# Attention filler, modulation weights, merges and gated products reordered in an adaptive-norm transformer layer

### Which function is being tuned?

```python
mod = (_silu(L0_c) @ L0_wmod).reshape(L0_c.shape[0], 6, 1, -1)
sa, ca, ga, sb, cb, gb = (mod[:, 0], mod[:, 1], mod[:, 2], mod[:, 3], mod[:, 4], mod[:, 5])
h = _layernorm(x, axis=-1) * (1 + ca) + sa
x = x + ga * attn(h)          # ga, gb are kept at 0.25 or more in size
h = _layernorm(x, axis=-1) * (1 + cb) + sb
x = x + gb * ffn(h)           # ffn: w_linear of gelu(h @ w0) * (h @ w1)

# attn, for each head, with blocks of 64 tokens:
p_cmp = softmax(where(cmp_mask, q @ k_cmp, -1e30)) * cmp_mask.any(-1)
imp = p_cmp + 2.0 * cur_blk
sel = top_k(imp, 8)           # the blocks that o_slc may look at
o_slc = softmax(where(slc_mask, s_full, -1e30)) @ v
o_swa = softmax(where(swa_mask, s_full, -1e30)) @ v   # 64 tokens back
o = o_cmp * g_cmp + o_slc * g_slc + o_swa * g_swa
```

### What does the change do?

- The M slot of a head moves from the eighth place of the head's list to the third, and OT from the fifth to behind the last W slot. That W slot gets three shares of filler, every other slot one.
- The modulation weights of head h + 1 are issued in stage h, before the values' weights; those of head 0 ahead of all stages.
- The merge loses its first operation, an addition of `afx` to the denominators. Row 64 of `T` now holds 1e-30 and row 64 of `vcx` holds ones in the denominators' columns, so that TensorE adds the floor; `vcx` is evacuated in 64 partitions.
- The block means of k are summed in four parts, one behind each window.
- `up(0)` waits for each norm tile of the first half by itself. The norm tiles of the first half are spread a little wider, and their first wait stands one residual later.
- The gated products of units 0 and 1 stand behind norm tiles 3 and 11 of the second half, and ScalarE's shifts of that half are split around its first two GELUs.

The declaration and the load of `afx` are left out of the diff.

```diff
@@ -17,6 +17,7 @@
 MASKPRE = -2048.0
 BIG = 1.0e9
 EPS = 1e-5
+FLOOR = 1e-30
 NP_RING = 5
 LAG = 2
 NE = 22
@@ -65,9 +66,6 @@
     gen = np.concatenate([B1, B2, B1, B2], 1)
     c["swab"] = np.stack([first, gen], 1).reshape(128, 1024).astype(BF)
     c["tri"] = (tk <= tq).astype(np.float32).astype(BF)
-    af = np.zeros((128, 8, 3), np.float32)
-    af[:, :, 2] = (own < 63).astype(np.float32).reshape(8, 128).T
-    c["afx"] = af.reshape(128, 24)
     return c
 
 
@@ -166,13 +164,13 @@
     pre = [Slot("VC", 0), Slot("C", 0), Slot("T", 0)]
     stages = []
     for h in range(16):
-        q = [_w_slot(h, 0), _w_slot(h, 2),
+        q = [_w_slot(h, 0), _w_slot(h, 2), Slot("M", h),
              _s_slot(h, [(0, 0, 4, 0)]), _s_slot(h, [(8, 0, 4, 0)])]
+        q += [_s_slot(h, [(1, 1, 3, 0), (3, 3, 1, 384)]), _s_slot(h, [(9, 1, 3, 0), (11, 3, 1, 384)]),
+              _s_slot(h, [(2, 2, 2, 0), (10, 2, 2, 256)]),
+              _w_slot(h, 4), _w_slot(h, 6)]
         if h > 0:
             q.append(Slot("OT", h - 1))
-        q += [_s_slot(h, [(1, 1, 3, 0), (3, 3, 1, 384)]), _s_slot(h, [(9, 1, 3, 0), (11, 3, 1, 384)]),
-              _s_slot(h, [(2, 2, 2, 0), (10, 2, 2, 256)]), Slot("M", h),
-              _w_slot(h, 4), _w_slot(h, 6)]
         for i in range(4):
             q += [_s_slot(h, [(i, 4, 4, 0)]), _s_slot(h, [(8 + i, 4, 4, 0)])]
         if h < 15:
@@ -216,9 +214,10 @@
                 el = el[:-2]
             if h == 14:
                 el = el[:[s.kind for s in el].index("C") - 1]
+            share = [3 if s.kind == "W" and s.js[0] == 6 else 1 for s in el]
             for k, s in enumerate(el):
-                s.f0 = (units * k // len(el)) // 2 * 2
-                s.f1 = (units * (k + 1) // len(el)) // 2 * 2 if k + 1 < len(el) else units
+                s.f0 = units * sum(share[:k]) // sum(share) // 2 * 2
+                s.f1 = units * sum(share[:k + 1]) // sum(share) // 2 * 2
                 s.done = [STAGE_WINS[h][u // 32] for u in range(s.f0, s.f1) if u % 32 == 31]
     return pre, stages, last
 
@@ -490,12 +487,13 @@
                 e.dma_start(out=wm[:, i % 8], in_=wmod[8 + k, :, 2 * part:2 * part + 2, :]
                             ).then_inc(S[f"wm_{i % 8}"], 16)
 
+        mod_load(0)
         for h in range(16):
             if h < 15:
                 kq_load(2 * h + 3)
+                mod_load(h + 1)
             if h % 2 == 0 and h < 14:
                 v_load(h // 2 + 1)
-            mod_load(h)
             if h < 14:
                 kq_load(2 * h + 4)
         e.wait_ge(S["win_ps"], len(WINS))
@@ -807,6 +805,8 @@
             for pr in range(2):
                 bank = pb[2 * (u % 2) + pr]
                 for dc in range(16):
+                    if u == 0 and pr == 0:
+                        e.wait_ge(S["h2_a"], dc + 1)
                     if u == 4 and pr == 0:
                         e.wait_ge(S["h2_b"], dc + 1)
                     mm = e.matmul(bank[:], wu_sb[:, hc % 4, pr, dc, :], h2[:, dc, hf * 512:(hf + 1) * 512],
@@ -831,7 +831,6 @@
             mm.then_inc(S["dn_ps"], 1)
 
         e.wait_ge(S["x2_rdy"], NWO - 2)
-        e.wait_ge(S["h2_a"], 16)
         for g in range(4):
             for u in range(32 * g, 32 * g + 32):
                 up(u)
@@ -922,7 +921,7 @@
                 e.wait_ge(S["vc_ps"], p + 1)
                 if NE * 2 * (p - 1) > 0:
                     e.wait_ge(S["pv"], NE * 2 * (p - 1))
-                e.activation(vcx[:, p % 2, :], b[:, 0:260], AF.Copy).then_inc(S["vc_done"], 1)
+                e.activation(vcx[0:64, p % 2, :], b[0:64, 0:260], AF.Copy).then_inc(S["vc_done"], 1)
             elif s.kind == "OT":
                 e.wait_ge(S["ot_ps"], s.h + 1)
                 e.activation(oT[:, s.h, :], b[:].bitcast(BF16), AF.Copy).then_inc(S["ot_done"], 1)
@@ -969,9 +968,8 @@
                          ).then_inc(S["h2_b"], 1)
 
         for u in range(128):
-            if u == 1:
-                for dc in range(16):
-                    shift2(dc)
+            for dc in ((0, 1, 2, 3), range(4, 12), range(12, 16))[u] if u < 3 else ():
+                shift2(dc)
             e.wait_ge(S["up_ps"], u + 1)
             if u - 1 > 0:
                 e.wait_ge(S["act_rdy"], u - 1)
@@ -1036,16 +1034,19 @@
             dst = (kr if kind == "K" else qr)[:, h % 2, w * 512:(w + 1) * 512]
             ci(e.tensor_tensor(dst, raw[:, i % 2, :], swp[:, i % 2, :], ALU.add))
             e.engine_nop().then_inc(S["rope"], 1)
-            if kind == "K" and w == 3:
-                kmean(h)
-
-        def kmean(h):
-            cw(e)
-            if h - 1 > 0:
-                e.wait_ge(S["c_ps"], h - 1)
-            ci(e.reduce_sum(kcf, kr[:, h % 2, :].rearrange("p (b t) -> p b t", t=64), axis=AX.X))
-            cw(e)
-            e.tensor_copy(kcmp[:, h % 2, :], kcf).then_inc(S["kc_done"], 1)
+            if kind == "K":
+                kmean(h, w)
+
+        def kmean(h, w):
+            cw(e)
+            if w == 0:
+                if h > 1:
+                    e.wait_ge(S["c_ps"], h - 1)
+            ci(e.reduce_sum(kcf[:, 8 * w:8 * w + 8],
+                            kr[:, h % 2, w * 512:(w + 1) * 512].rearrange("p (b t) -> p b t", t=64), axis=AX.X))
+            if w == 3:
+                cw(e)
+                e.tensor_copy(kcmp[:, h % 2, :], kcf).then_inc(S["kc_done"], 1)
 
         for k in range(4):
             cast(k)
@@ -1070,7 +1071,11 @@
         e.wait_ge(S["mod_ps"], 32)
         ones_ap = v_sb.rearrange("p a t (b n) -> p (a t) b n", b=2)[:, :, :, 128:130]
         e.memset(ones_ap, 1.0)
-        e.memset(T[64:128], 0.0)
+        ci(e.memset(T[64:128], 0.0))
+        ci(e.memset(vcx[64:128], 0.0))
+        cw(e)
+        e.memset(T[64:65], FLOOR)
+        e.memset(vcx.rearrange("p a (b n) -> p (a b) n", b=2)[64:65, :, 128:130], 1.0)
         e.memset(sel[:, :, 64:128], 0.0)
         e.engine_nop().then_inc(S["ones_v"], 1)
         for wi in range(4):
@@ -1126,10 +1131,8 @@
                 e.wait_ge(S["g_rdy"], 1)
             ob = obk(j)
             den = ob[:, 0:390].rearrange("p (a b) -> p a b", b=130)[:, :, 128]
-            dn, rc, cf = (dsc[:, i % 2, 4 * k:4 * k + 3] for k in range(3))
-            ci(e.tensor_tensor(dn, den, afx[:, 3 * j:3 * j + 3], ALU.add))
-            cw(e)
-            ci(e.reciprocal(rc, dn))
+            rc, cf = (dsc[:, i % 2, 4 * k:4 * k + 3] for k in range(2))
+            ci(e.reciprocal(rc, den))
             cw(e)
             ci(e.tensor_tensor(cf, rc, gat[:, j * 48 + 3 * h:j * 48 + 3 * h + 3], ALU.mult))
             cw(e)
@@ -1238,6 +1241,14 @@
             else:
                 e.tensor_tensor(t, t, rstd2, ALU.mult).then_inc(S["h2_n"], 1)
 
+        def gated(u):
+            hc, hf = UNITS[u]
+            e.wait_ge(S["gel"], u + 1)
+            if u % 32 == 0 and u > 0:
+                e.wait_ge(S["dn_ps"], u)
+            e.tensor_tensor(act[:, hc % 16, hf * 512:(hf + 1) * 512], gel_sb[:, u % 2, :],
+                            pb[2 * (u % 2) + 1][:], ALU.mult).then_inc(S["act_rdy"], 1)
+
         for i in range(16):
             residual(i)
         done = 0
@@ -1245,9 +1256,10 @@
             residual(i)
             if i == 17:
                 moments2(0)
+            if i == 18:
                 e.wait_ge(S["rstd2"], 1)
                 e.wait_ge(S["x2_rdy"], 16)
-            while 18 <= i and done < min(16, (i - 17) * 16 // 13 + 1):
+            while 18 <= i and done < min(16, (i - 17) * 15 // 13 + 1):
                 norm2(0, done)
                 done += 1
         moments2(1)
@@ -1255,6 +1267,8 @@
         e.wait_ge(S["x2_rdy"], NWO)
         for dc in range(16):
             norm2(1, dc)
+            if dc in (3, 11):
+                gated(dc // 8)
 
         def dn_out(i):
             l, hf = i // 2, i % 2
@@ -1266,13 +1280,8 @@
 
         for g in range(4):
             for u in range(32 * g, 32 * g + 32):
-                hc, hf = UNITS[u]
-                e.wait_ge(S["gel"], u + 1)
-                if u == 32 * g:
-                    if 32 * g > 0:
-                        e.wait_ge(S["dn_ps"], 32 * g)
-                e.tensor_tensor(act[:, hc % 16, hf * 512:(hf + 1) * 512], gel_sb[:, u % 2, :],
-                                pb[2 * (u % 2) + 1][:], ALU.mult).then_inc(S["act_rdy"], 1)
+                if u >= 2:
+                    gated(u)
             for i in range(32 * g, 32 * g + 32):
                 dn_out(i)
 
```

More of the change, by code:

```diff
@@ L270, in build_nc @@
     tri_c = din("tri", (128, 128), BF16)
-    afx_c = din("afx", (128, 24))
     outT = nc.dram_tensor("outT", [D, OT], F32, kind="ExternalOutput").ap()
@@ L317, in build_nc @@
     banda = sbt("banda_sb", [128, 158], BF16)
-    afx = sbt("afx_sb", [128, 24], F32)
     modv = sbt("modv", [128, 96], F32)
@@ L412, in build_nc @@
     first_c = [(cT_sb[:], cT), (ones[:], ones_c), (identf[:], identf_c)]
-    late_c = [(ident[:], ident_c), (tri[:], tri_c), (banda[:], banda_c), (afx[:], afx_c),
```

(1 more changed line is left out.)

### Where does the old version spend its time?

The page is one execution under the profiler, slowest core; times in us unless marked ns, Lnnn a source line. Parts: engine busy times, 40 slices in busy tenths (PEclk is TensorE's granted clock), DMA queues, the critical chain, the costliest instruction groups (busy, mean ns, idle before and its releaser), DMA issues.

```text
span 2654.0 us, 37203 instructions; the slowest of 8 cores (2643.0 to 2654.0 us)
## 1 busy us (share of the span) xinstructions
PE 2414.2 (91%) x13714; PEld 1265.8 (48%) x13956; DVE 818.6 (31%) x1990; ACT 595.9 (22%) x955; POOL 268.3 (10%) x415
## 2 busy tenths in 40 slices
PE   4366999999999999979689999999999999999999
PEld 1124565565666666644234444444444444444444
DVE  2426444454444445444721112011120111201112
ACT  2013444444544545431210000000000000000000
POOL 1100100001010001026500000000000000000000
PEclk8568999999999999989899999999999999999999
DMA  9962615334161533392334426344263442634445
GB/s 214 162 140 74 107 26 87 64 57 84 30 104 19 94 65 60 61 194 68 57 64 80 80 48 111 64 80 80 48 111 64 80 80 48 111 64 80 80 90 132
DMA packets 58639, 223.04 MB, mean 84 GB/s; under 512 B 7264, under 2 KB 7776, under 8 KB 47200
## 3 DMA queue, kind: packets, MB, share of 16 engines
q0 software_dynamic: 49680, 184.77, 40.9%
q1 hardware_dynamic: 8784, 35.88, 3.9%
HBM read 396.98 MB, written 8.39 MB: 153 GB/s over the span
## 4 chain that ended last, share of the span: by engine, by line
PE 76%; DVE 11%; DMA 6%; issue 5%; ACT 1%; DVEq 1%; POOL 0%; SPq 0%; ACTq 0%; POOLq 0%
PE pb L812 33%; PE pb L829 17%; PE pb L598 8%; PE pb L605 7%; DMA ARENA<-wmod 4%; PE pb L773 2%; DMA ARENA<-xw 2%; PE pb L665 2%; PE pb L700 2%; PE pb L730 2%; PE pb L663 2%; DVE ARENA L1137 1%; DVE ARENA L1139 1%; DVE ARENA L1231 1%; DVE ARENA L1005 1%
## 5 line engine op out<-in xcount | busy, mean ns | idle before, releaser
L812 PE MATMUL pb<-ARENA 128*128 128x512 bf16 x4014 | 885.2, 380 | 32.1 <-DVE ARENA L1274 16.2
L812 PEld LDWEIGHTS pb<-ARENA 128*128 128x128 bf16 x4096 | 401.6, 98 | 515.0 <-issue 34.8
L829 PE MATMUL pb<-ARENA 128*128 128x512 bf16 x2007 | 440.5, 379 | 2.2
L605 PE MATMUL pb<-ARENA 128*128 128x512 bf16 x1482 | 369.8, 387 | 13.7 <-DVE ARENA L1013 10.3
L1274 DVE TENSOR_TENSOR ARENA<-ARENA,pb 128x512 bf16<-128x512 bf16 x128 | 88.0, 688 | 788.3 <-ACT ARENA L978 788.3
L978 ACT ACTIVATE ARENA<-pb 128x512 bf16<-128x512 f32 x128 | 76.5, 598 | 1128.2 <-PE pb L812 1128.2
L829 PEld LDWEIGHTS pb<-ARENA 128*128 128x128 bf16 x2048 | 200.4, 98 | 241.6
L913 ACT ACTIVATE ARENA<-pb 128x512 bf16<-128x512 f32 x352 | 209.5, 597 | 327.0 <-PE pb L665 223.0
L598 PE MATMUL pb<-ARENA 128*128 128x256 bf16 x2048 | 247.1, 273 | 0.0
L605 PEld LDWEIGHTS pb<-ARENA 128*128 128x128 bf16 x1536 | 148.0, 99 | 170.0 <-issue 24.2
L598 PEld LDWEIGHTS pb<-ARENA 128*128 128x128 bf16 x2048 | 197.5, 98 | 39.3
(11 more groups left out here) (117 smaller groups left out, 1619.5 us busy)
## 6 DMA issues: line engine op xcount, KB each, us to landing
ARENA<-wu POOLq DMA_DIRECT2D x64, 1024.0 KB, 8.4
ARENA<-wmod POOLq DMA_DIRECT2D x128, 256.0 KB, 13.1
ARENA<-wl POOLq DMA_DIRECT2D x64, 512.0 KB, 6.6
ARENA<-wmod POOLq DMA_DIRECT2D x32, 512.0 KB, 22.4
ARENA<-xw SPq DMA_DIRECT2D x16, 1024.0 KB, 15.8
ARENA<-wk POOLq DMA_DIRECT2D x16, 512.0 KB, 19.4
ARENA<-wq POOLq DMA_DIRECT2D x16, 512.0 KB, 6.2
ARENA<-wv POOLq DMA_DIRECT2D x8, 1024.0 KB, 10.4
```

The lines of the kernel that those rows point to most:

```text
L605: mm = e.matmul(pjb(wi)[:], wqk_sb[:, (2 * h + (kind == "Q")) % 3, dc, :], hT[:, dc, w * 512:(w + 1) * 512], start=(dc == 0), stop=(dc == 15))
L812: mm = e.matmul(bank[:], wu_sb[:, hc % 4, pr, dc, :], h2[:, dc, hf * 512:(hf + 1) * 512], start=(dc == 0), stop=(dc == 15))
L829: mm = e.matmul(pb[4 + i % 4][:], wl_sb[:, l % 4, hl, :], act[:, hl, hf * 512:(hf + 1) * 512], start=(hl == 0), stop=(hl == 15))
```

### How fast was the old version?

| | |
|---|---|
| time, median of three runs | 2654.59 us |
| profiled execution: its time, its span | 2655.6 us, 2654.0 us |
| TensorE products, busy | 2414.2 us (91%) |
| TensorE weight loads, busy | 1265.8 us (48%) |
| VectorE / ScalarE / GpSimd, busy | 818.6 / 595.9 / 268.3 us |
| 280 to 1130 us (attention), TensorE busy, granted clock | 798.64 us, 1.00 |
| 1130 to 1180 us (the last head), TensorE busy, granted clock | 34.12 us, 0.83 |
| 1280 to 1340 us (second norm), TensorE busy, granted clock | 30.62 us, 0.74 |
| 1340 to 2654 us (gated feed-forward), TensorE busy, granted clock | 1303.77 us, 1.00 |
| the operation on VectorE that adds `afx`, between 600 and 1300 us | 84 times, 155 ns |

### What happened to the run time?

New time over old: 0.976, so faster.

The kernel after took 2590.66 us against 2654.59 us: a ratio of 0.976, with a 95% interval of 0.9731 to 0.9788. In some executions the cores of a die show a lower clock and the kernel takes longer; such runs (here 2658.78 and 2881.87 us of the first three, and 3015.69 us of two later ones) are left out of every comparison, which leaves 2590.66 and 2591.48 us.

The account below looks back on a forecast made before the run. TensorE was taken to bound the kernel, busy 91% of the span. From 2654.6 us, 28 us for attention and 14 us for the transition came off and 3 us were added: 2615.6, say 2617 us, range 2600 to 2638 us.

Parts of the forecast that it names:

- What bounds the kernel, and where: Whole kernel: TensorE, busy 91% of the span, is the bound, so the change can win only its idle stretches.
- Attention, 28 us forecast: Attention stages: some 32 of 42.4 us of waits for merges go, about 4 us return as new waits.
- The short merge: Attention stages: each merge on VectorE loses one short operation; no time of its own was given.
- New waits, 4 us forecast: Attention: about 4 us come back because the modulation slot's own bank is wanted again two short slots later.
- The modulation slot as the cover of the first pair of banks: Attention: this slot, 3.40 us of products needing no output bank, runs just before the first values of a head.
- The cover of tiles 4 to 7: Attention: transposes and a triple share of projections stand ahead of the second pair of banks, where a 1.51 us wait shows.
- Second norm and first units, 14 us forecast: Between output projection and gated layer: 4 us, 9 us and 1 us of returned clock, together 14 us won.
- The first unit's start behind single norm tiles: Before the gated layer: the first 16 products of unit 0 no longer follow the last norm tile, 4 us won.
- The two gated products between norm tiles: Second norm: units 2 and 3 run inside the 16.2 us wait; small waits for norm tiles remain, 9 us won.
- Start, 3 us of loss forecast: Start: 2 MB of modulation weights load beside the third x window, where TensorE waits for casts; 3 us added.
- The forecast way to a slower kernel: Start and attention: x windows 15 us late, exponentials uncovered 0.15 us in 352 slots (53 us); about 2680 us.

### Why the prediction missed its size

The main cause of the gain: products and transposes that need no output bank now run where TensorE used to stand for VectorE's merges. The new order alone (of the slots, the filler shares and the loads) brought 34.2 us (2652.0 to 2617.8 us), and taking it out of the finished kernel gave back 36 us (2590.7 to 2626.8 us), more than half of the 63.9 us. Both halves of the order are needed. The waits for merges went mostly by the transposes of the last head, moved behind the last W slot: on core 7 the first value product of tile 7 waited 24.0 us for merges in heads 0 to 14 before, 20.5 us with everything but the order, 4.3 us with the transposes moved and even shares, and none after. The early modulation slot, with its loads a stage ahead, keeps TensorE from waiting for weights in their place: with this slot and its loads put back the waits for merges stayed away, but the stretch took 841.8 us, against 816.2 us after and 845.5 us with the whole order put back. (The stretch runs from the C slot of head 0 to that of head 15 and took 857.8 us before.) The rest of the 63.9 us is the merge without its addition of `afx`, which overlaps with the order, and the second norm with the first gated units. The time waited for a merge fell from 42.3 to 4.3 us with the order alone, and to 3.2 us in the whole kernel (medians over the cores).

- **What bounds the kernel, and where.** Right. The gain came from TensorE's idle stretches: 46.5 us in the attention stage (41.6 to the last head, 4.9 in it), 1.6 us in the output projection, 10.6 us at the second norm and the first gated units.
- **Attention, 28 us forecast, 46.5 us measured: this is the step that failed.** Its main mechanism was right (the work moved ahead of a waiting product takes the place of the wait) and its terms were too small. It had 32 of 42.4 us of waits for the merge vanish; 39 did. It counted a wait at the length of its row; each costs 0.16 us more, since the row starts from the drawn end of the last product (0.22 us) and not from where the next could have started (0.06 us). That is an estimated 4.6 us for 29 waits on core 7. It left out the clock: in the kernel before, TensorE fell to 1.2 GHz twice between 290 and 1120 us on six of the eight cores, once on one and never on one, at some 1.7 us a time, and in the kernel after on none. Of the 26.3 us by which the time was missed, this step is 18.5 us.
- **The short merge was treated as a detail.** The merge lost its first operation, which the prediction named in one sentence, with no time of its own. With that alone the kernel took 2628.0 and 2633.0 us against 2652.0: some 20 us, and half of the waits for the merge. Together with the order it also has a second job. With the order alone, slots waited 14.7 us on core 7 for the bank of the modulation slot, which VectorE reached late, behind merges; in the whole kernel 2.2 us of that is left up to the last head.
- **New waits, 4 us forecast.** About right in size and in kind: slots wait for the modulation slot's bank, on core 7 for 2.2 us in 4 waits up to the last head and 3.3 us in one wait there. On the slowest core the profile shows 5.4 us in 13 waits for a mask instead; that core lacks 46 records of products, and the row comes from the gaps that they leave.
- **The modulation slot as the cover of the first pair of banks.** Not borne out with the short merge. The forecast had it cover tiles 0 to 3 of a head, where only the first value product of tile 3 waited. The shorter merge alone took these waits from 8.5 to 0.3 us on core 7, heads 0 to 14. With the modulation slot alone back in its old place they are 1.4 us there and 8 us in the whole span, and what grew were waits for weights (29.7 us for the values' on core 0; with the loads in the old order too, 18.3 us for the modulation's own). With the long merge the order as a whole removed the 8.5 us; how much of that is the modulation slot was not tried. The cover of tiles 4 to 7, transposes and a triple share of filler, was right: 24.0 us of waits at tile 7 became none. The transposes carry it; the triple share is worth 1.6 us.
- **Second norm and first units, 14 us forecast, 10.6 us measured.** The first unit's start behind single norm tiles won about what was said (4 us forecast, 11.6 us of waits became 7.1). The two gated products between norm tiles won less (9 us forecast, 16.2 us of waits became 8.5): the waits of units 2 and 3 were expected to be small and are 5.6 and 2.9 us, and 31 products behind the first of them still took 8.68 us.
- **Start, 3 us of loss forecast for modulation weights loaded earlier, none measured.** From the last modulation product of the first stage to the first attention slot both kernels took 99.8 and 99.7 us: the earlier loads cost TensorE nothing there.
- **The forecast way to a slower kernel**, thinner shares that leave exponentials uncovered, didn't come: in the kernel after, ScalarE's exponentials hold up TensorE for under 1 us on the profiled core.

On core 7 the stretch is 39.7 us shorter, and the named terms come to 40.2 us: 32.2 of waits in the profile's rows, 4.6 that those rows leave out, and 3.4 for two falls of the clock.

### What carries over to other kernels?

When an engine in a row of small stages waits for a buffer to come free, move the work that needs no such buffer there: here that brought some 35 us with no work added or removed. Number the waiting instruction by tile before choosing what to move: one tile of eight had 24 of the 33 us. Price such a wait by the distance between the starts of products, not by its row, and look at the granted clock in slices of a few us. When a slot moves, its loads move with it: a load that waits for a late slot holds up everything queued behind it, and an experiment that moves the one without the other measures the queue.

### What did the runs show of the hardware?

- A stream of products with waits of 0.26 and 1.65 us in it, 2 us apart, was followed by about 3 us at 1.2 GHz, though the engine's mean clock over the attention stage reads 1.00.
- Cores that run the same program differ in such falls: between 290 and 1120 us two on six cores, one on core 1 and none on core 6. The stretch from the first to the last C slot spread from 855.9 to 862.4 us, but not by them alone: core 6, without a fall, took longer than core 7 with two (858 against 856 us). With the waits for the merge gone, it spread from 816.1 to 817.3 us.
- With more waits for weights the clock fell more often: with the modulation slot moved back, core 0 waits 29.7 us for the values' weights and shows eight slices of 10 us under the full clock between 300 and 790 us, and its stretch is 858.9 us; core 3 waits 5.6 us and has 826.4 us.
- In one kernel cores 4 and 5 ran the output projection at a granted clock of 0.81 and took 134.1 us for it, while cores 6 and 7 of the same die ran it at 1.00 in 112.6 us.
